# Replaying a bitonic sort's swaps with predicated copies on Trainium2

### What is the reference?

```python
def score_to_weight(score):
    n = shp[-1] * shp[-2]
    flat = score.reshape(-1, n)
    tau = jnp.argsort(-flat, axis=-1)
    ranks = (jnp.argsort(tau, axis=-1) + 1) / n
    weights = -jnp.log(ranks).reshape(shp)
    return weights / jnp.sum(weights, axis=-1, keepdims=True)

def trend_attention(q, k, value):          # q = k = centred x
    score = -(q2[..., :, None] + k2[..., None, :] - 2.0 * qk)
    return einsum('bdnm,bdmh->bdnh', score_to_weight(score), value)

x = x + conv0(layernorm(x)); x = x + scan0(layernorm(x))    # scan: y = sigmoid(wx + y @ V.T)
x = x + conv1(layernorm(x)); x = x + scan1(layernorm(x))
```

### What was edited?

For a half stage with the pairs (lo, hi), ScalarE now copies lo into a spare tile `kept` of 16-bit integers. VectorE then copies hi over lo where the byte mask is set, and `kept` over hi where it is set. The mask is used as loaded, without widening. The two `kept` tiles are used in turn; ScalarE waits for the last write to lo in the stage before and for the second copy of two half stages ago, VectorE's first copy waits for `kept`. The mask's buffer comes free after the second copy instead of after the widening.

```diff
@@ ranks: sync @@
                 if j >= RING:
-                    sp.wait_ge(s["widened"], j - RING + 1)
+                    sp.wait_ge(s["unsort"], c.swapped_at[j - RING])
@@ ranks: vector @@
-                    both.append((j, h, lo, hi, packed(c.place_diff[h], lo), packed(c.wide_mask[j % WIDE_RING], lo)))
+                    both.append((j, lo, hi, packed(c.mask[j % RING], lo), packed(c.kept[j % 2], lo)))
                     j += 1
-                left = [needed(before, max(p, p_before), h) for h in range(2)]
-                p_before = p
-                for _, h, lo, hi, diff, _ in both:
-                    if left[h]:
-                        dve.wait_ge(own.sem, own.at(left[h]))
-                    own.did(dve.tensor_tensor(diff, lo, hi, ALU.subtract))
-                first = own.n - len(both)
-                for m, (jj, h, lo, hi, diff, mask) in enumerate(both):
-                    dve.wait_ge(own.sem, own.at(first + m + 1))
-                    dve.wait_ge(s["widened"], jj + 1)
-                    own.did(dve.tensor_tensor(diff, diff, mask, ALU.mult))
-                first = own.n - len(both)
-                for m, (jj, h, lo, hi, diff, mask) in enumerate(both):
-                    dve.wait_ge(own.sem, own.at(first + m + 1))
-                    own.did(dve.tensor_tensor(lo, lo, diff, ALU.subtract))
-                    before[h] = own.did(dve.tensor_tensor(hi, hi, diff, ALU.add))
+                for jj, lo, hi, mask, kept in both:
+                    dve.wait_ge(s["mask_in"][jj % RING], 16 * (jj // RING + 1))
+                    dve.wait_ge(s["kept"], jj + 1)
+                    if c.undone_at[jj]:
+                        dve.wait_ge(own.sem, own.at(c.undone_at[jj]))
+                    own.did(dve.copy_predicated(lo, mask, hi))
+                for jj, lo, hi, mask, kept in both:
+                    dve.wait_ge(own.sem, own.at(c.swapped_at[jj] - len(both)))
+                    n = own.did(dve.copy_predicated(hi, mask, kept))
@@ ranks: scalar @@
+            act.wait_ge(s["places_set"], 1)
             for j in range(total):
-                n = work[total - 1 - j][4]
-                act.wait_ge(s["mask_in"][j % RING], 16 * (j // RING + 1))
-                if j >= WIDE_RING:
-                    act.wait_ge(s["unsort"], c.mask_used[j - WIDE_RING])
-                act.activation(c.wide_mask[j % WIDE_RING][:, 0:n], c.mask[j % RING][:, 0:n], ACT.Copy).then_inc(s["widened"], 1)
+                _, p, k, h, n = work[total - 1 - j]
+                lo, _ = pairs(c.places, p, k, h)
+                if c.undone_at[j]:
+                    act.wait_ge(s["unsort"], c.undone_at[j])
+                if j >= 2:
+                    act.wait_ge(s["unsort"], c.swapped_at[j - 2])
+                act.activation(packed(c.kept[j % 2], lo), lo, ACT.Copy).then_inc(s["kept"], 1)
@@ new: which step a half has to wait for @@
+def unsort_needed(before, p_before, p, k, h):
+    if max(p, p_before) < SLOTS // 2 or (p == p_before and k < p and h == 0):
+        return before[h]
+    return max(before)
```

More of the change, by code:

```diff
@@ L417 @@
 RING = 8
-WIDE_RING = 4
 def halves():
@@ L510, in _ @@
             dve.wait_ge(s["places_set"], 1)
-            before, p_before = [0, 0], 0
             j = 0
             while j < total:
-                stage, p = work[total - 1 - j][0:2]
-                both = []
+                stage, both = work[total - 1 - j][0], []
                 while j < total and work[total - 1 - j][0] == stage:
-                    _, _, k, h, n = work[total - 1 - j]
+                    _, p, k, h, n = work[total - 1 - j]
                     lo, hi = pairs(c.places, p, k, h)
-                    both.append((j, h, lo, hi, packed(c.place_diff[h], lo), packed(c.wide_mask[j % WIDE_RING], lo)))
+                    both.append((j, lo, hi, packed(c.mask[j % RING], lo), packed(c.kept[j % 2], lo)))
@@ L539, in _ @@
+                for jj, lo, hi, mask, kept in both:
+                    dve.wait_ge(own.sem, own.at(c.swapped_at[jj] - len(both)))
+                    n = own.did(dve.copy_predicated(hi, mask, kept))
+                    assert n == c.swapped_at[jj]
             dve.wait_ge(own.sem, own.at(own.n))
@@ L554, in _ @@
                 act.activation(lo, packed(c.less[h], lo), ACT.Copy).then_inc(s["lesser_back"], 1)
+            act.wait_ge(s["places_set"], 1)
             for j in range(total):
-                n = work[total - 1 - j][4]
-                act.wait_ge(s["mask_in"][j % RING], 16 * (j // RING + 1))
-                if j >= WIDE_RING:
-                    act.wait_ge(s["unsort"], c.mask_used[j - WIDE_RING])
-                act.activation(c.wide_mask[j % WIDE_RING][:, 0:n], c.mask[j % RING][:, 0:n], ACT.Copy).then_inc(s["widened"], 1)
+                _, p, k, h, n = work[total - 1 - j]
+                lo, _ = pairs(c.places, p, k, h)
[4 more added lines that the diff above has]
+                act.activation(packed(c.kept[j % 2], lo), lo, ACT.Copy).then_inc(s["kept"], 1)
 def unsort_schedule():
-    work = halves()
-    used, n, j = [], 0, 0
+    work = halves()[::-1]
+    undone, swapped = [], []
+    after, p_before, j = [0, 0], 0, 0
     while j < len(work):
[L569 to L574, removed]
+        stage, p, k, _, _ = work[j]
+        both = [w[3] for w in work if w[0] == stage]
+        left = [unsort_needed(after, p_before, p, k, h) for h in range(2)]
+        n = 2 * j
+        for m, h in enumerate(both):
+            undone.append(left[h])
+            after[h] = n + len(both) + m + 1
+            swapped.append(after[h])
+        p_before = p
+        j += len(both)
+    return undone, swapped, 2 * len(work) + 1
 def mixing(nc, c, x, x1, batch):
@@ L1352, in program @@
             c.mask = [c.sb(f"mask{r}", [P, SLOTS // 4], U8) for r in range(RING)]
-            c.wide_mask = [c.sb(f"wide_mask{r}", [P, SLOTS // 4], I16) for r in range(WIDE_RING)]
-            c.place_diff = [c.sb(f"place_diff{h}", [P, SLOTS // 4], I16) for h in range(2)]
+            c.kept = [c.sb(f"kept{h}", [P, SLOTS // 4], I16) for h in range(2)]
             c.mask_scratch = scratch("swap_masks", [len(halves()), P, SLOTS // 4], U8)
@@ L1368, in program @@
             c.inv_sum = [c.sb(f"inv_sum{u}", [P, HALF]) for u in range(2)]
-            c.mask_used, unsort_steps = unsort_schedule()
+            c.undone_at, c.swapped_at, unsort_steps = unsort_schedule()
             c.sort_counts = (3 * len(halves()), unsort_steps)
@@ L1373, in program @@
             sort = semaphores(c, "sort", keys_in=2, band_closed=0, places_set=0, sort=0, unsort=0, lesser_back=0, places_found=0,
-                              ranks_out=0, widened=0, mask_stored=RING, mask_in=RING)
+                              ranks_out=0, kept=0, mask_stored=RING, mask_in=RING)
             mix = semaphores(c, "mix", mix_in=2, weights=0, v_ready=0, residual=0, mixed=0, mix_out=2, half_ranks=0,
```

### What does the profiler show before the change?

One profiled execution on the slowest core, in us unless ns is written; L12 is line 12 of the kernel. 1 busy time (PEld: TensorE's weight loads), 2 busy tenths in 40 slices (PEclk: granted clock), 3 DMA queues, 4 the chain that ended last, 5 costly groups with the idle time before them and its releaser, 6 DMA issues. The chain is left out here.

```text
span 42598.3 us, 292702 instructions
## 1 busy us (share of the span) xinstructions
PE 20409.9 (48%) x71716; PEld 14250.6 (33%) x71716; DVE 26455.2 (62%) x38372; ACT 13473.2 (32%) x25491; POOL 1833.7 (4%) x1686
## 2 busy tenths in 40 slices
PE   0030302003030300205777777778888877777777
PEld 0020201002020200104565555643333355555555
DVE  8979797997979798895222222269999941111111
ACT  3323332333333333335222222233333352222222
POOL 0000000000000000002000000000000020000000
PEclk6565656556565655658555555579999975555555
DMA  2131312112131312214000000011111120000000
GB/s 66 49 73 47 76 43 64 55 48 74 48 75 44 72 45 56 67 49 103 25 25 25 25 25 26 25 33 35 37 35 35 36 74 17 17 17 17 17 17 16
DMA packets 1990888, 1845.84 MB, mean 43 GB/s; under 512 B 485328, under 2 KB 1698768, under 8 KB 1989584
## 3 DMA queue, kind: packets, MB, share of 16 engines
q1 hardware_dynamic: 1988112, 1843.36, 15.8%
q10 hardware_dynamic: 2496, 0.01, 0.0%
HBM read 1024.02 MB, written 819.00 MB: 43 GB/s over the span
## 5 line engine op out<-in xcount | busy, mean ns | idle before, releaser
L985 PE MATMUL psum<-scan_y,rnn_vt 128*128 128x16 f32 x32764 | 9890.3, 382 | 4010.6 <-ACT scan_y L1007 3738.9
L985 PEld LDWEIGHTS psum<-scan_y,rnn_vt 128*128 128x128 f32 x32764 | 8212.7, 310 | 6371.2 <-ACT scan_y L1007 6269.1
L1007 ACT ACTIVATE scan_y<-psum,rnn_bias 128x16 f32<-128x16 f32 x16384 | 4473.1, 273 | 11494.9 <-PE psum L985 11494.9
L635 PE MATMUL psum<-rank_tile,ident 128*128 128x512 f32 x512 | 270.4, 611 | 16061.1 <-DMA x_tile<-in_x_dram 16061.1
L919 DVE TENSOR_TENSOR scan_out<-scan_x,psum 128x512 f32<-128x512 f32 x512 | 352.3, 688 | 9163.4 <-PE psum L968 9163.4
L635 PEld LDWEIGHTS psum<-rank_tile,ident 128*128 128x128 f32 x512 | 79.3, 196 | 16062.6 <-issue 16062.6
L554 ACT ACTIVATE keys<-less 128x2048 f32<-128x2048 f32 (+11 forms) x1448 | 2576.5, 1779 | 6357.3 <-DVE keys L505 6357.3
L561 ACT ACTIVATE wide_mask<-mask 128x2048 int16<-128x2048 uint8 (+11 forms) x1448 | 2402.6, 1705 | 3979.2 <-DVE place_diff L533 3978.6
L503 DVE TENSOR_TENSOR mask<-keys 128x2048 uint8<-128x2048 f32 (+11 forms) x1448 | 2974.2, 2054 | 416.4 <-issue 213.3
L505 DVE TENSOR_TENSOR keys<-keys 128x2048 f32<-128x2048 f32 (+11 forms) x1448 | 2972.9, 2053 | 0.0
L504 DVE TENSOR_TENSOR less<-keys 128x2048 f32<-128x2048 f32 (+11 forms) x1448 | 2972.8, 2053 | 0.0
(11 more groups left out here) (178 smaller groups left out, 27592.4 us busy)
## 6 DMA issues: line engine op xcount, KB each, us to landing
scan_x<-x_mixed SPq DMA_DIRECT2D x512, 256.0 KB
rank_tile<-rank_band SPq DMA_DIRECT2D x256, 384.0 KB, 3.5
normed_tile<-normed SPq DMA_DIRECT2D x128, 640.0 KB, 6.3
swap_masks<-mask SPq DMA_DIRECT2D x304, 256.0 KB, 2.0
mask<-swap_masks SPq DMA_DIRECT2D x304, 256.0 KB, 2.6
x_tile<-in_x_dram SPq DMA_DIRECT2D x128, 512.0 KB, 3.8
dist_band<-dist_tile SPq DMA_DIRECT2D x128, 512.0 KB, 3.3
x_tile<-in_x_dram SPq DMA_DIRECT2D x256, 256.0 KB, 3.6
```

What stands on the lines that cost most here:

```text
L985: pe.matmul(c.bank[u][:, columns(k)], vt, y, start=False, stop=True, skip_group_check=True).then_inc(s["pre_ready"], 1)
L1007: act.activation(c.scan_y[u][:, e], c.bank[u][:, e], ACT.Sigmoid, bias=c.rnn_bias[layer][:, :]).then_inc(s["y_ready"], 1)
```

### What were the times without the change?

| | |
|---|---|
| time, median of 3 | 42561.85 us |
| span of the profiled execution | 42598.3 us |
| VectorE busy | 26455.2 us (62%) |
| ScalarE busy | 13473.2 us (32%) |
| TensorE busy | 20409.9 us (48%) |
| VectorE busy from 0 to 19000 us | 16699.43 us |
| ScalarE busy from 0 to 19000 us | 6035.17 us |
| TensorE busy from 0 to 19000 us | 2578.23 us |

### What did the forecast say?

The prediction took VectorE as the bound where the change acts: 42562 us, less a 1234 us gain (7181.7 removed, 5948 added), plus 140 us for ScalarE's copies, gives about 41470 us, range 40950 to 42250.

### Faster or slower?

The kernel now needs 0.85% less time.

The changed kernel takes 42203.85 us (median of 4 runs), the kernel before 42562.51 us beside it: 358.7 us less, a ratio of 0.9915 with a 95% interval of 0.9903 to 0.9928. The time lies in the predicted range, but the gain is a third of the 1092 us that were forecast.

The account below looks back on a forecast made before the run.

Parts of the forecast that it names:

- the removed work: VectorE's four replay operations per half stage: their summed busy times, 7181.7 us, were forecast to be shed.
- The added work: Two predicated copies per half stage on VectorE in the replay, 2896 in all at 2054 ns: 5948 us forecast.
- The wait for ScalarE: ScalarE's copy in the replay's chain: mostly hidden under VectorE, 0.1 us allowed for each of 1448 copies, about 140 us.
- the masks: Mask loads for the replay: slightly faster pace with eight buffers ahead, no wait expected.
- The rival with two passes: Replay's predicated copies take two passes, 4108 ns each: 11897 us replace 7182, time about 47280 us; chance of slower overall 0.21.
- The rival at the 16-bit rate: Replay's predicated copies run at the 16-bit rate, ScalarE's copy becomes the bound: time towards 40100 us; no separate chance given.

### Why was the prediction right in direction and three times too high?

The replay got shorter by 44.8 us per batch (831.00 to 786.20 us), 358 us in all, where 1092 us were forecast.

**The main cause: the removed work was worth 6648 us, not 7182.** This is the step of the prediction that failed most. It added up the busy times of the four removed operations, 1930.8 + 1928.9 + 1767.0 + 1555.0 us, and took the sum as what VectorE sheds. On the clock the replay lasted 831.00 us in the first batch, 830.21 of them busy, or 6648 us for eight batches: 534 us less. VectorE starts an instruction while the record of the one before it still runs: two successive updates of 1.28 us start 1.14 us apart, and a line's busy sum takes such an overlap out only where an instruction follows another of the same line. The two updates alternate, so both sums hold it in full. With one of the two left out, the kernel before took 1750.5 us less, not the 1928.9 us of its line.

By a page of the Trainium skill (Perfetto Trace Analysis, section "Optimizing Scalar/DVE Operations") an instruction's profiled latency holds about twice VectorE's data access overhead of about 60 ns, and the second half overlaps with the next instruction. The trace agrees on the overlap, but not on one size for it: in the replay of the kernel before, its median is 71 ns in the last batch and 315 ns in the second.

**The added work: right in sum, by luck, as two errors cancel.** Forecast were two predicated copies per half stage, 2896 in all, at the 2054 ns of the sort's compare: 5948 us. With ScalarE's copies left out the replay took 743.66 us in the first batch, 5949 us for eight. The copies' rows are about 100 ns longer than assumed (2158 and 2144 ns), all of it where the places lie in runs of 1, 2 or 4, and the overlap takes about as much off again. So the sum put a true clock time for the new work against an inflated one for the old. The net of VectorE's work alone is 8 x (831.00 - 743.66) = 699 us, where the prediction had 1234; the run without ScalarE's copies measured 698 us below the kernel before.

**The wait for ScalarE: 340 us, not 140.** ScalarE's copy of lo now stands in the chain. The prediction allowed 0.1 us for each, from the slack between mean durations. In the trace the wait isn't spread: of the 181 copies into lo in a batch, 23 wait for ScalarE, 39.2 us in all. For the masks, where no wait was expected, there is next to none: of the 322.1 us in which VectorE stood idle before these copies, 313.9 are put down to ScalarE. Some of these waits in the first batch, from the timeline of the kernel after:

```profile
1386.94 4.80 DVE L531 COPY_PREDICATED places<-mask,places 128x2048 int16<-128x2048 uint8 x2 [3.97 <-ACT kept L561]
1391.63 4.73 DVE L534 COPY_PREDICATED places<-mask,kept 128x2048 int16<-128x2048 uint8 x2
1396.39 3.71 ACT L561 ACTIVATE kept<-places 128x2048 int16<-128x2048 int16 x2 [7.78 <-DVE places L534]
1398.39 4.84 DVE L531 COPY_PREDICATED places<-mask,places 128x2048 int16<-128x2048 uint8 x2 [2.03 <-ACT kept L561]
...
1409.87 4.88 DVE L531 COPY_PREDICATED places<-mask,places 128x2048 int16<-128x2048 uint8 x2 [2.03 <-ACT kept L561]
...
2024.75 1.06 ACT L561 ACTIVATE kept<-places 128x1024 int16<-128x1024 int16 x1 [3.61 <-DVE places L534]
2026.24 2.55 DVE L531 COPY_PREDICATED places<-mask,places 128x1024 int16<-128x1024 uint8 x2
2026.42 1.06 ACT L561 ACTIVATE kept<-places 128x1024 int16<-128x1024 int16 x1 [0.61 <-DVE places L534]
2028.70 2.35 DVE L534 COPY_PREDICATED places<-mask,kept 128x1024 int16<-128x1024 uint8 x2
2030.02 3.71 ACT L561 ACTIVATE kept<-places 128x2048 int16<-128x2048 int16 x2 [2.54 <-DVE places L534]
2032.02 4.50 DVE L531 COPY_PREDICATED places<-mask,places 128x2048 int16<-128x2048 uint8 x2 [0.95 <-ACT kept L561]
```

Two kinds of stage make them. In the stages that span all 8192 places (p = 4096; the first that the replay does) the half that comes first needs both halves of the stage before. ScalarE therefore starts at 1396.39, when the last predicated copy has just ended (1391.63 + 4.73 = 1396.36), and VectorE stands still for its whole copy, 2.03 us, 13 times a batch with the boundaries next to these stages. And where a stage of 1024 pairs is followed by one of 2048, ScalarE's 2048-pair copy of about 1.86 us has only a VectorE copy of about 1.2 us to hide under: some 0.95 us of wait in eight such places and 1.23 us in a ninth, 8.9 us together. With the 3.97 us at the start that is 39.2 us a batch, 314 us in all. The lost overlaps make it 340 us: without ScalarE's copies the first replay is 786.20 - 743.66 = 42.5 us shorter, and of the gain over the kernel before, 698 us without them and 359 with them, 339 us are lost.

**Together:** a VectorE net of 699 us less 340 us of waiting is 359 us; measured 358.7. Relative to the forecast gain of 1092 us, the mis-sized removal took 534 and the waits 200 more than allowed.

**The rival with two passes didn't come:** it let a predicated copy pass twice over its operands, at 4108 ns, and the trace has 2151. **The rival at the 16-bit rate didn't come either,** and not for the reason given: the prediction held that the byte mask, not being 16 bits wide, keeps the copy from the faster rate. With a 16-bit mask in its place the copies still took 2159 and 2144 ns. The Trainium skill (VectorE: DVE Perf Modes, section "What auto-detection actually checks") names 16-bit tensors with a step of one as a condition of the doubled rate, and adds that a built-in operation is capped by the modes enabled for it. The run is in line with the second, though it doesn't show the reason: with 16-bit operands, and in stages whose places lie in one run of 2048, the two copies still took 2291 and 2287 ns.

### What carries over to other kernels?

When an edit swaps many short instructions for fewer long ones, price the old work by the length of its stretch, or by the distance from one start to the next, not by the sum of its lines: each instruction's tail lies under its successor, and lines that alternate count it twice. Do the same for the new work, or the comparison is lopsided. Where a copy on another engine enters a chain, don't compare mean durations: go through the kinds of stage and ask what else runs while the copy runs; where nothing does, the whole copy is exposed.

### What did the runs show of the hardware that was not expected?

The predicated copy is slow where the runs of adjacent places are short. In the timeline of the kernel after, the pair of copies of about 2048 places each takes 4.80, 4.84 and 4.88 us in the first three stages, where the runs are 1, 2 and 4 places long, and 4.49 us in the next one with runs of 8:

```profile
1421.40 4.49 DVE L531 COPY_PREDICATED places<-mask,places 128x2048 int16<-128x2048 uint8 x2 [2.03 <-ACT kept L561]
```

In runs of 1 or 2 a copy doesn't get shorter with fewer pairs either: with 1024 pairs it takes 2462 ns on average. Of the next two lines, each a pair of copies with 1024 places, the first has runs of 16 and the second runs of one:

```profile
2026.24 2.55 DVE L531 COPY_PREDICATED places<-mask,places 128x1024 int16<-128x1024 uint8 x2
...
2141.38 4.68 DVE L531 COPY_PREDICATED places<-mask,places 128x1024 int16<-128x1024 uint8 x2
```

The sort's 32-bit operations show far less of this: with 2047 pairs, where the stride is two, they take 2294 ns on average, as with 2048 (2288 ns); only with few single pairs are they slower too (1024 of them: 1972 ns, against 1225 in long runs). Sorted by the length of the runs in the trace, the 1152 copies with runs of 1, 2 or 4 take 2387 ns on average and the other 1744 take 1994, where the sort's compare over the same pairs takes 2140 and 1997. So short runs are the whole reason why the copies' mean is 2151 and not 2054 ns: in longer runs the price taken from the sort holds to 3 ns. Why short runs cost a 16-bit predicated copy more wasn't tested.
